# Layer-1 attention weights prepared on ScalarE and GpSimd, constants in one transfer, inputs laid out by partition, gate and up products as two blocks, and new instruction orders

**Profiler page.** The page is one execution under the profiler, slowest core; times in us unless marked ns, Lnnn a source line. Parts: engine busy times, 40 slices in busy tenths (PEclk is TensorE's granted clock), DMA queues, the critical chain, the costliest instruction groups (busy, mean ns, idle before and its releaser), DMA issues.

```text
span 197.0 us, 4060 instructions; the slowest of 8 cores (192.3 to 197.0 us)
## 1 busy us (share of the span) xinstructions
PE 183.2 (93%) x1529; PEld 155.0 (79%) x1538; DVE 132.4 (67%) x321; ACT 89.6 (45%) x196; POOL 80.6 (41%) x85
## 2 busy tenths in 40 slices
PE   7889987999999999999899996999999999999993
PEld 2487853597658599999898954769689999999992
DVE  2499999853584248767879737648664978566451
ACT  2256792099618945242356743040643232433330
POOL 3179597004944790100531699100052331342341
PEclk9999995799999999999999999589999999999999
DMA  4997317200070034000111350000000000001001
GB/s 106 240 267 228 87 39 201 80 5 3 2 213 28 0 94 149 2 3 0 51 51 63 83 159 2 0 0 3 0 0 3 0 2 3 0 0 57 0 0 53
DMA packets 6846, 11.21 MB, mean 57 GB/s; under 512 B 1382, under 2 KB 4268, under 8 KB 6828
## 3 DMA queue, kind: packets, MB, share of 16 engines
q1 hardware_dynamic: 6684, 10.25, 18.7%
q0 software_dynamic: 144, 0.72, 1.3%
HBM read 10.44 MB, written 0.52 MB: 56 GB/s over the span
## 4 chain that ended last, share of the span: by engine, by line
PE 59%; DVE 17%; issue 5%; ACT 3%; POOL 3%; POOLq 0%; DVEq 0%; ACTq 0%
PE bank L745 7%; PE bank L747 6%; PE bank L746 6%; PE bank L187 5%; PE bank L814 4%; PE bank L816 3%; PE bank L815 3%; PE bank L407 3%; PE bank L363 3%; PE bank L335 3%; DVE x_norm L213 3%; PE bank L389 3%; PE bank L349 2%; PE bank L392 2%; DVE negm L550 2%
## 5 line engine op out<-in xcount | busy, mean ns | idle before, releaser
L745 PE MATMUL bank<-xT_hi,wff_hi 128*128 128x256 f32 x152 | 43.7, 288 | 0.0
L746 PE MATMUL bank<-xT_lo,wff_hi 128*128 128x256 f32 x152 | 43.0, 283 | 0.0
L747 PE MATMUL bank<-xT_hi,wff_lo 128*128 128x256 f32 x152 | 42.9, 283 | 0.0
L254 POOL TENSOR_TENSOR wff_lo<-wstage,wff_hi 128x768 fp32r<-128x768 f32 x19 | 35.4, 1881 | 11.8 <-ACT wff_hi L250 11.7
L745 PEld LDWEIGHTS bank<-xT_hi,wff_hi 128*128 128x128 f32 x152 | 29.1, 191 | 0.6 <-ACT prob L508 0.2
L746 PEld LDWEIGHTS bank<-xT_lo,wff_hi 128*128 128x128 f32 x152 | 29.1, 191 | 0.0
L747 PEld LDWEIGHTS bank<-xT_hi,wff_lo 128*128 128x128 f32 x152 | 29.1, 191 | 0.0
L802 POOL TENSOR_TENSOR h_lo<-late,h_hi 128x256 fp32r<-128x256 f32 x22 | 16.2, 741 | 28.0 <-ACT h_hi L779 27.9
L770 ACT ACTIVATE late<-bank 128x256 f32<-128x256 f32 x38 | 14.4, 382 | 28.2 <-PE bank L747 28.1
L779 ACT CAST h_hi<-late 128x256 fp32r<-128x256 f32 x38 | 15.4, 405 | 24.7 <-DVE late L797 14.3
L187 PE MATMUL bank<-idle_operand 128*128 128x512 bf16 x77 | 24.2, 449 | 1.7 <-DVE idle_operand L1284 1.0
(11 more groups left out here) (132 smaller groups left out, 380.7 us busy)
## 6 DMA issues: line engine op xcount, KB each, us to landing
wstage<-w_moe SPq DMA_DIRECT2D x11, 384.0 KB, 3.7
wstage<-w_ff SPq DMA_DIRECT2D x8, 384.0 KB, 3.7
prob<-wqkv SPq DMA_DIRECT2D x3, 256.0 KB, 6.9
sel<-c_sel POOLq DMA_DIRECT2D x1, 704.0 KB, 6.0
x_res<-x_in SPq DMA_DIRECT2D x2, 256.0 KB, 4.8
out<-x_res SPq DMA_DIRECT2D x2, 256.0 KB, 3.0
prob<-wo SPq DMA_DIRECT2D x1, 256.0 KB, 4.8
late<-wq SPq DMA_DIRECT2D x1, 256.0 KB
```

Source lines behind the costliest of these rows:

```text
L254: nc.gpsimd.tensor_tensor(wff_lo[:, slot_of(n), :], wstage[:, n % STAGES, :], wff_hi[:, slot_of(n), :].bitcast(F32), ALU.subtract).then_in ...
L745: pe.matmul(o, wh, xh, start=(c == 0), stop=False)
L746: pe.matmul(o, wh, xl, start=False, stop=False)
L747: mm = pe.matmul(o, wl, xh, start=False, stop=(c == NC - 1))
```

**Starting point.**

| | before |
|---|---|
| time, median of 3 runs | 198.7 us (197.93 to 199.78) |
| profiled execution | 198.67 us; span of its slowest core 197.0 us |
| spans of the 8 cores | 192.3 to 197.0 us |
| busy: PE, DVE, ACT, POOL | 183.2 us (93%), 132.4 (67%), 89.6 (45%), 80.6 (41%) |
| of PE, the `keep_busy` matmuls (L187) | 77 records, 24.2 us |
| x DMA, q0 weights DMA, to landing | 256 KB, 4.8 us; 256 KB, 6.9 us |
| a 384 KB piece of feed-forward weights | 3.7 us to landing |

**Reference program.**

```python
x = x + _L0_attn_ref(_layernorm(x, axis=-1), ...)   # 16 heads of 16, rope, causal softmax
x = x + _L0_ffn_ref(_layernorm(x, axis=-1), ...)    # silu(gate) * up, width 1024
x = x + _L1_attn_ref(_layernorm(x, axis=-1), ...)   # 16 query heads in 4 groups, 4 key heads, biases
x = x + _L1_ffn_ref(_layernorm(x, axis=-1), ...)    # 8 experts of 176, the best 2 of each token
...
# inside the expert layer
scores = jnp.einsum('btd,ed->bte', x, Wg)
topk_s, topk_i = jax.lax.top_k(scores, TOP_K)
...
    h = jax.nn.silu(jnp.einsum('btd,hd->bth', x, W1[e])) * jnp.einsum('btd,hd->bth', x, W2[e])
    y = y + w[..., e:e + 1] * jnp.einsum('bth,dh->btd', h, W3[e])
```

**Change tried.**

- `layer1_hi` is moved from DVE to ACT and `layer1_lo` from DVE to POOL. The layer-1 key, value, gate and query-sum columns now lie side by side in one staging area, and so do the biases, so there are three copies instead of seven, and three subtractions instead of seven.
- The identity, mask, cosine, sine, pick and triangle constants come in one transfer of 400 columns, the second on the queue. Before, they were six transfers; the first PE transposes now wait for all of them. The mask is one bfloat16 tile that is broadcast, not four copies.
- Inputs and output lie in DRAM in the order of the partitions. The layer-1 weights are loaded before feed-forward pieces 1 and 2, and the selector constants later.
- `pe_up` makes the gate product (n = 0) or the up product (n = 1) of a piece, so that other work can stand between them.
- The orders of ACT, DVE, POOL and PE are made anew, with other banks. The `keep_busy` matmuls in the order fall from 84 to 42; 17 groups of before are gone (67 matmuls), five new ones (25) are there. In A0 the transposes and score rows of the second sequence (`pe_tr(pe, 1, ...)`, `pe_rows(pe, 1, ...)`) alternate with those of the first; A1 of the first sequence begins earlier in F0 of the second, and the first F1 pieces stand in the stretch from F0 to F1.

```diff
+        consts = sb("consts", [P, CONSTS])
+        ident = consts[:, 0:P]
+        cos, sin = (consts[:, k:k + NT * HD].rearrange("p (j d) -> p j d", j=NT) for k in (2 * P, 2 * P + NT * HD))
+        pickcol = consts[:, 2 * P + 2 * NT * HD:2 * P + 2 * NT * HD + HEADS0]
+        tri = consts[:, CONSTS - NEXP * NEXP:CONSTS]
+        constb = sb("consts_b", [P, 2 * P], BF16)
+        identb, maskb = constb[:, 0:P], constb[:, P:2 * P]
         half = sb("minus_half", [P, TILES])
-        bias = sb("bias_rows", [P, 2 * E], F32R)
-        bias_raw = sb("bias_raw", [P, 2 * E + P])
...
-        bq_sum = sb("bq_sum", [P, 4 * HD])
...
                 dve.wait_ge(S.gate, s * NGATE + 2)
 
-                tri_b = tri[:, :, :].rearrange("p e f -> p (e f)").rearrange("p (o n) -> p o n", o=1)\
+                tri_b = tri.rearrange("p (o n) -> p o n", o=1)\
...
 
 
-            def pe_up(pe, s, m, bank):
-                if m == 0:
+            def pe_up(pe, s, m, n, bank):
+
+                if m == 0 and n == 0:
                     pe.wait_ge(S.xT_lo, s + 1)
-                if s == 0:
+                if s == 0 and n == 0:
                     pe.wait_ge(wf.lo, first + m + 1)
...
+                o = ps[bank][:, n * T:(n + 1) * T]
+                for c in range(NC):
+                    c0 = (n * NC + c) * P
+                    wh, wl = (w[:, slot, c0:c0 + P] for w in (wff_hi, wff_lo))
+                    xh, xl = (t[:, s, c * T:(c + 1) * T] for t in (xT_hi, xT_lo))
+                    pe.matmul(o, wh, xh, start=(c == 0), stop=False)
+                    pe.matmul(o, wh, xl, start=False, stop=False)
+                    mm = pe.matmul(o, wl, xh, start=False, stop=(c == NC - 1))
+                if n:
+                    mm.then_inc(S.up_ps, 1)
...
-        def layer1_hi(dve):
-            dve.wait_ge(setup.sum1, 1)
-
-            dve.wait_ge(A0.qk_ps, NSEQ * A0.A.RB)
-            dve.wait_ge(A0.v_ps, NSEQ)
-            for dst, src in zip(layer1_parts(wat_hi), (q_sum[:, :, :], raw_kv, raw_o)):
-                nc.vector.tensor_copy(dst, src)
-            nc.vector.tensor_copy(wg_hi[:, :], gate_raw[:, :])
-            for dst, src in zip(bias_parts(0, P), (bq_sum[:, :], bias_raw[:, E:E + P], bias_raw[:, E + P:2 * E + P])):
-                cp = nc.vector.tensor_copy(dst, src)
-            cp.then_inc(setup.hi1, 1)
-
-        def layer1_lo(dve):
-            dve.wait_ge(setup.hi1, 1)
-            for dst, src, hi in zip(layer1_parts(wat_lo), (q_sum[:, :, :], raw_kv, raw_o), layer1_parts(wat_hi)):
-                nc.vector.tensor_tensor(dst, src, hi.bitcast(F32), ALU.subtract)
-            nc.vector.tensor_tensor(wg_lo[:, :], gate_raw[:, :], wg_hi[:, :].bitcast(F32), ALU.subtract)
-
-            for dst, src in zip(bias_parts(32, 64), (bq_sum[32:64, :], bias_raw[32:64, E:E + P],
-                                                 bias_raw[32:64, E + P:2 * E + P])):
-                lo = nc.vector.tensor_tensor(dst, src, dst.bitcast(F32), ALU.subtract)
-            lo.then_inc(setup.lo1, 1)
-
+        def layer1_hi(act):
+
+            act.wait_ge(setup.sum1, 1)
+            act.wait_ge(A0.qk_ps, NSEQ * A0.A.RB)
+            act.wait_ge(A0.v_ps, NSEQ)
+            for dst, src in zip(layer1_parts(wat_hi), (stage1[:, :, 0:NK1], stage1_o)):
+                nc.scalar.copy(dst, src)
+            nc.scalar.copy(bias[:, :], bias_cols).then_inc(setup.hi1, 1)
+
+        def layer1_lo(pool):
+
+            pool.wait_ge(setup.hi1, 1)
+            for dst, src, hi in zip(layer1_parts(wat_lo), (stage1[:, :, 0:NK1], stage1_o), layer1_parts(wat_hi)):
+                sub = nc.gpsimd.tensor_tensor(dst, src, hi.bitcast(F32), ALU.subtract)
+            sub.then_inc(setup.lo1, 1)
+            pool.wait_ge(setup.lo1, 1)
+            low = bias[32:64, :]
+            nc.gpsimd.tensor_tensor(low, bias_cols[32:64, :], low.bitcast(F32), ALU.subtract).then_inc(setup.lo1, 1)
+            pool.wait_ge(setup.lo1, 2)
...
-            sp.dma_start(x[:, 0:NT, :], x_v[:, 0:NT, :]).then_inc(setup.x_in[0], 16)
-            sp.dma_start(ident[:, :], c_ident).then_inc(setup.ident, 16)
-            sp.dma_start(w0_part(raw0, 0), wqkv_v[:, :, 0:E]).then_inc(setup.w_raw[0], 16)
-            sp.dma_start(x[:, NT:, :], x_v[:, NT:, :]).then_inc(setup.x_in[1], 16)
-            for b in (1, 2):
-                sp.dma_start(w0_part(raw0, b), wqkv_v[:, :, b * E:(b + 1) * E]).then_inc(setup.w_raw[b], 16)
-            for dst, src in ((cos, c_cos), (sin, c_sin)):
-                sp.dma_start(dst[:, :, :], src).then_inc(setup.const, 16)
-            sp.dma_start(wstage[:, STAGES - 1, 0:P], c_mask).then_inc(setup.const, 16)
-            sp.dma_start(pickcol[:, :], c_pick).then_inc(setup.const, 16)
-            sp.dma_start(tri[:, :, :], c_tri).then_inc(setup.const, 16)
-            sp.dma_start(w0_part(raw0, 3), wo0.rearrange("(c p) n -> p c n", p=P)).then_inc(setup.w_raw[3], 16)
-            for n in range(STAGES - 1):
+            sp.dma_start(x[:, 0:NT, :], x_in[:, 0:NT, :]).then_inc(setup.x_in[0], 16)
+            sp.dma_start(consts[:, :], c_all).then_inc(setup.const, 16)
+            sp.dma_start(w0_part(raw0, 0), w_at0[:, 0, :, :]).then_inc(setup.w_raw[0], 16)
+            sp.dma_start(w0_part(raw0, 1), w_at0[:, 1, :, :]).then_inc(setup.w_raw[1], 16)
+            sp.dma_start(x[:, NT:, :], x_in[:, NT:, :]).then_inc(setup.x_in[1], 16)
+            for b in (2, 3):
+                sp.dma_start(w0_part(raw0, b), w_at0[:, b, :, :]).then_inc(setup.w_raw[b], 16)
+            weights_in(sp, 0)
+            sp.dma_start(raw_q, wq1).then_inc(setup.raw1, 16)
+            sp.dma_start(stage1[:, :, 4 * HD:NK1], w_kvg1).then_inc(setup.raw1, 16)
+            sp.dma_start(stage1_o, wo1).then_inc(setup.raw1, 16)
+            sp.wait_ge(setup.bias_zero, 1)
+            sp.dma_start(bias_raw[0:33:32, 0:E], bq1).then_inc(setup.raw1, 16)
+            sp.dma_start(bias_raw[0:33:32, E + 4 * HD:2 * E + 12 * HD], bkvo1).then_inc(setup.raw1, 16)
+            weights_in(sp, 1)
+            weights_in(sp, 2)
+            for n in range(STAGES, PIECES0 + PIECES1):
                 weights_in(sp, n)
...
             nc.gpsimd.memset(RA.v[:, :, :, :, HD:2 * HD], 1.0)
+            nc.gpsimd.memset(ones[:, :].bitcast(F32), 1.0)
             nc.gpsimd.memset(RF.wT[:, :].bitcast(F32), 0.0)
             pool.drain().then_inc(setup.pool_init, 1)
-            pool.wait_ge(setup.const, 16 * 5)
-            nc.gpsimd.tensor_copy(pick[:, :], pickcol[:, :]).then_inc(setup.pool_init, 1)
-            pool.dma_start(RF.sel[:, :, :], c_sel).then_inc(setup.sel, 16)
-            A0.rope_sum(pool, "pool", 0, 0)
-            A0.rope_sum(pool, "pool", 0, 1)
-            weights_lo(pool, 0)
+            ln_scale(pool, A0, 0)
+            ln_scale(pool, A0, 1)
             A0.rope_sum(pool, "pool", 1, 0)
             A0.rope_sum(pool, "pool", 1, 1)
+            weights_lo(pool, 0)
+            pool.wait_ge(setup.const, 16)
+            nc.gpsimd.tensor_copy(pick[:, :], pickcol).then_inc(setup.pick, 1)
             weights_lo(pool, 1)
             weights_lo(pool, 2)
-            weights_lo(pool, 3)
-            weights_lo(pool, 4)
+            layer1_lo(pool)
...
+            layer1_hi(act)
...
-            A0.v_dup(dve, 0, 1)
-            A0.v_rope(dve, 1, 1, 0)
-            layer1_hi(dve)
-            A0.v_max(dve, 0, 0, 2)
-            A0.v_max(dve, 0, 1, 4)
...
-            layer1_lo(dve)
...
             keep_busy(pe, 14)
-            pe.wait_ge(setup.ident, 16)
+            pe.wait_ge(setup.const, 16)
             pe_xT(pe, A0, 0, 0)
             keep_busy(pe, 3)
             pe.wait_ge(setup.w_lo, 1)
             A0.pe_proj(pe, 0, 1, 0, E, A0.qk_ps)
-            keep_busy(pe, 1)
             pe.wait_ge(setup.w_lo, 2)
             A0.pe_proj(pe, 0, 2, E, E, A0.qk_ps)
+            pe_xT(pe, A0, 1, 3)
             pe.wait_ge(setup.w_lo, 3)
-            A0.pe_proj(pe, 0, 3, 2 * E, E, A0.v_ps)
-            pe_xT(pe, A0, 1, 4)
-            keep_busy(pe, 3)
+            A0.pe_proj(pe, 0, 4, 2 * E, E, A0.v_ps)
             A0.pe_proj(pe, 1, 5, 2 * E, E, A0.v_ps)
             A0.pe_proj(pe, 1, 6, 0, E, A0.qk_ps)
+            pe.wait_ge(setup.bias_zero, 1)
             pe.wait_ge(A0.xT_lo, 1)
-            A0.pe_proj(pe, 1, 0, E, E, A0.qk_ps)
-            keep_busy(pe, 6)
+            A0.pe_tr(pe, 0, 0, 0, 0)
             pe.wait_ge(A0.rope_terms, 3)
...
-            A0.pe_masks(pe, 0, 1, 5, 0)
-            A0.pe_rows(pe, 0, 0, 2, 4)
-            A0.pe_rows(pe, 0, 1, 5, 0)
-            pe.wait_ge(A0.k_sb, 2)
-            pe.wait_ge(A0.k_sb, 3)
-            A0.pe_masks(pe, 0, 2, 6, 1)
...
+            A0.pe_tr(pe, 1, 0, 1, 5)
             pe.wait_ge(A0.row_max, 4)
             pe.wait_ge(A0.row_max, 5)
-            A0.pe_masks(pe, 0, 5, 0, 6)
-            keep_busy(pe, 1)
-            A0.pe_rows(pe, 0, 5, 0, 6)
-            keep_busy(pe, 9)
+            A0.pe_masks(pe, 0, 4, 4, 1)
...
+            pe.wait_ge(A1.exps, 1)
```

(195 more changed lines are left out.)

1043 lines of the change are left out of this document (480 added, 563 removed).

**Forecast.** No single limit: TensorE full of real work from 70 to 115 us and from 150 us, VectorE the limit early. 198.7 - 3.5 - 2 - 2.5 = 190.7 us, expected between 185.5 and 197.

**Effect.** New time over old: 0.9394, so faster.

The kernel went from 198.52 to 186.5 us (186.34 to 187.2, 4 runs each side): ratio 0.9394, 95% interval 0.933 to 0.9458, 12.0 us less. All eight cores gained: their spans in the profiled executions were 192.3 to 197.0 us and are 182.0 to 184.8 us.

A forecast was written before the change was run, and what follows sets the result against it.

The forecast's parts named there:

- Layer-1 work off VectorE: 24.31 to 29.73 us, before the first row maximum: moving the weight preparation off VectorE gives up to 5.4 us, 3.5 us kept.
- The discount that the prediction took: Early layer-1 preparation: up to 5.4 us cut to 3.5 us, after naming VectorE's two rope sums and ScalarE's three copies.
- Maxima of the second sequence among the first's work: 30 to 38.5 and 50 to 60 us: ScalarE, underused there, gets these maxima earlier by the new order; 2 us.
- Filler between F0 and F1: 114 to 131 us: earlier layer-1 attention and early expert pieces fill part of 7.4 us of filler; 2.5 us.
- The change takes none of it away: 70 to 115 us and from 150 us on: TensorE is full of real work, which the change does not reduce.
- Halved gate and up products: 114 to 131 us: halved gate and up blocks give 0.5 us of the 2.5 us expected there.
- Constants and layouts: Ahead of the first transposes: 205 KB of constants instead of 64 KB costs 0.6 us, about what longer weight-transfer rows return.
- The way to the slower side: Half clock in two more stretches adds 6 us, bank waits 2 us, other gains halved: 203 us; slower given 0.06.

**Why the prediction was right in sum, and where its terms were wrong.**

**The outcome.** 190.7 us was predicted (185.5 to 197.0) and 186.5 us measured: right direction, inside the range, the gain half as large again as the 8 us expected. The main cause is the new instruction orders. With the orders and banks of before and everything else changed the kernel took 198.44 us, as before (ratio 0.9999); with the new orders too, 186.5 us. They let TensorE do real work where filler and waits stood: its filler fell by 10.7 us, the span by 12.2 us. They need two other parts of the change: with the new orders but the layer-1 split back on VectorE the kernel took 193.46 us, and with the new orders but each gate product moved down to its up product 191.88 us. The parts don't add up: moving the layer-1 split off VectorE was worth 2.5 us in the old orders (196.53 us) and 7.0 us in the new ones. Which stretch of the orders gives how much was not tried, nor what the banks do that changed with them. Along the second sequence, which ends last (A0, F0, A1, F1 are attention and feed-forward of layers 0 and 1), the sum of the prediction compares so: 3.5 us gained by the end of A0, where 5.5 us were expected; nothing in F0; 4.3 us from there to the end of A1, where 2.5 us were expected; 4.2 us in the last stage, where nothing was. One term too large and two too small make the total come nearer than its parts, and that is luck.

**Layer-1 work off VectorE, 3.5 us expected.** That VectorE's 5.4 us of copies stood on the chain from 24.3 to 29.7 us was read rightly; that the scores stood in their banks meanwhile was not. TensorE wrote the first score rows from 26.51 to 27.2 us, so they waited for the last 2.5 us only. With the split moved in the old orders, 2.78 us of the relief turned into a wait for the score rows, and 2.5 us came through (1.1 to 3.8 us by the interval). The discount that the prediction took was for ScalarE's extra copies and VectorE's extra rope sums; the true next limit was TensorE's rows.

**Maxima of the second sequence among the first's work, 2 us expected.** The two terms, 5.5 us together, should be seen at the end of A0. For the first sequence it comes 5.7 us earlier (62.2 us before, 56.5 us after), but for the second, whose maxima the term is about, only 3.5 us (79.2 and 75.7 us). The idle stretch of ScalarE from 50 to 60 us is filled by the new orders: 4.32 us of work before, 4.76 us with the relief of VectorE alone, 9.03 us after. The stretch from 30 to 38.5 us is not theirs alone: ScalarE's work went from 0.83 us to 5.42 us and TensorE's clock from 0.60 to 1.00 with the relief alone, and ScalarE's to 7.83 us with the whole change. What the term is worth by itself was not measured.

**Filler between F0 and F1, 2.5 us expected.** Mis-sized. From the end of F0 to the end of A1, second sequence, the stage fell from 38.0 us (114.4 to 152.4) to 33.7 us (110.9 to 144.6), 4.3 us. The filler in it fell from 7.8 to 4.3 us, and the mean clock of the transition rose from 0.80 to 1.00.

**"The change takes none of it away" for the full stages.** This is the step that failed, in one of the two full stages. F0 of the second sequence took 35.2 us before and after, as the prediction had it. The last stage was full of TensorE work before and after, yet fell from 41.3 us (152.4 to 193.7) to 37.1 us (144.6 to 181.7). Expert pieces had been moved from it into the earlier gaps: 306 matmuls are left instead of 335, which at the 0.12 us at which they follow each other are 3.5 us, and TensorE's busy time in the stage fell by 4.2 us. A full stage gets shorter when a gap elsewhere takes its work, and the prediction counted only what happened inside the gaps.

**Halved gate and up products, 0.5 us expected.** 5.4 us measured (3.4 to 6.7 us by the intervals), by moving the gate products down to their up products. At one place the gate product's six matmuls, 0.7 us of work, had stood ahead of a set of transposes; with the product moved behind them, TensorE waits 2.17 instead of 1.44 us there. On six of eight cores its clock then falls to 0.66 to 0.74. From the end of A0 to the end of F0 of the second sequence the loss is 2.7 us, 1.6 us of it slower matmuls. That only halves, and not whole pieces, can stand in such waits is a reading and not shown, as whole pieces at the early places were not tried.

**Constants and layouts, no net cost expected.** Wrong in the old orders. There they and the new loads cost 1.2% (ratio 0.9999 against 0.9876 without them), about 2.4 us. The attention-0 weights take 8.7 us to land (median) where they took 6.9 us before the change, the first x tile is used at 5.31 instead of 3.75 us, and the first projection starts at 11.26 instead of 8.68 us. The prediction priced the constants ahead of the first transposes; the wait that counted was for the query weights. That the constants and the key weights, queued around them, hold these back fits the run with the loads in the order of before, in which the query weights were ready 2.6 us earlier. The DMA engines moved 355 GB/s from 10 to 15 us instead of 246, as busy in both, which fits the longer rows; the transfer that was needed first still came later. The gap then took the clock to 0.53 to 0.83 on all cores. In the new orders no price is shown: neither the first instructions in another order (187.22 us) nor that together with the loads of before (186.7 us) brought anything back.

**The way to the slower side.** The prediction feared that TensorE would fall to half clock with half the filler gone. In the changed kernel that happens at the start (0.50 from 10 to 15 us on three cores, about 0.67 on four; on the three 0.82 to 0.92 up to 20 us), and then not before the last 5 us, where the work runs out (0.61 to 0.91 on seven cores). Real work stands in the gaps. The fear is real one step away: with 3.9 us of VectorE work put back, the clock fell to 0.50 to 0.64 on seven of eight cores between 45 and 50 us, in orders that have no filler there.

**What to carry to other kernels.**

Where a kernel has filler or idle time on its fullest engine, count the whole of it as the most that a reordering can give, also when it lies far from the full stages: work moved out of a full stage into a gap shortens the full stage. Here filler and idle time were 38 us, and 12 us came of it. Before crediting a relief on one engine, look for the wait that stands right behind it in the same order; a relief of 5.4 us gave 2.5 us in one order and one of 3.9 us gave 7.0 us in another. Where a piece of the fullest engine's work stands can matter as much as a whole relief: gate products moved a few places down cost 5.4 us. And a transfer bundled ahead of the first one needed can delay the start; whether that reaches the end is a matter of what stands behind it, about 2.4 us in one order and nothing that could be found in the other.

**What the runs showed of the hardware.**

**VectorE copies that last as long as a GpSimd instruction.** A cast of 16 columns took 1.79 us in the kernel before, and a later subtraction of the same 16 columns 0.163 us. Timeline of VectorE, then of GpSimd (POOL):

```profile
25.86 1.79 DVE L946 CAST wg_hi<-gate_raw 128x16 fp32r<-128x16 f32 x1
27.57 0.18 DVE L948 CAST bias_rows<-bq_sum 128x64 fp32r<-128x64 f32 x1
27.67 2.06 DVE L948 CAST bias_rows<-bias_raw 128x128 fp32r<-128x128 f32 x2
```

```profile
25.75 3.83 POOL L254 TENSOR_TENSOR wff_lo<-wstage,wff_hi 128x768 fp32r<-128x768 f32 x2
```

Two GpSimd subtractions follow each other here, the first from 25.75 us and of about 1.9 us. The cast ends at 27.65 us, when the first ends; a short cast slips between them; the next, of 1.92 us, ends about with the second. That is why 5.4 us stood on the chain for copies of which the undisturbed ones took 0.18 to 0.29 us each, and in the changed kernel with the layer-1 split back on VectorE three wider casts of the same data took 2.0 us, also beside GpSimd work. With the layer-1 split alone moved off VectorE, a cast of 128 columns started at 10.77 us and took 1.81 us beside four GpSimd memsets of 0.31 to 0.95 us, which follow each other up to 12.50 us; in the kernel before, where only a small GpSimd operation on 2 columns ran beside it, it took 0.23 us. The Trainium skill, page "SBUF — State Buffer", section "SBUF: two separate sides", describes it as an exclusive lock on the port pair that VectorE and GpSimd share, held for a whole instruction; the rows of the subtractions agree, and beside the memsets the cast lasted through several of them. The reductions on the chain, which read PSUM, kept 0.67 us beside the same GpSimd work.

**The clock sits at a low level behind a gap, and every core for itself.** With the layer-1 split back on VectorE in the new orders, TensorE waited from about 40.1 to 41.9 us and the granted clock was 0.50 from 45 to 50 us, which is 1.2 of 2.4 GHz, with TensorE 5.00 of 5.00 us busy; one core of eight kept 0.96 in the same window. In the kernel before, three cores kept 1.00 from 120 to 130 us: two of them spanned 192.3 and 192.4 us, and the third, which had been at 0.51 from 35 to 40 us, 195.3 us; the five others had 0.66 to 0.83 there and spanned 195.4 to 197.0 us. The Trainium skill, page "TensorE: Matmul & The Clock Gate", section "What's actually happening", calls the lower level the default, which activity releases; the two levels agree with these rows.
